# Another order of work on the engines, and six weight loads issued together, in a two-layer RWKV and mixture-of-experts kernel

**Profile.** One profiled execution on the slowest core, in us unless ns is written; L12 is line 12 of the kernel. 1 busy time (PEld: TensorE's weight loads), 2 busy tenths in 40 slices (PEclk: granted clock), 3 DMA queues, 4 the chain that ended last, 5 costly groups with the idle time before them and its releaser, 6 DMA issues. The chain is left out here.

```text
span 600.7 us, 8204 instructions
## 1 busy us (share of the span) xinstructions
PE 481.6 (80%) x2744; PEld 376.5 (63%) x2744; DVE 299.4 (50%) x618; ACT 218.9 (36%) x486; POOL 197.8 (33%) x201
## 2 busy tenths in 40 slices
PE   6933995777995899999996879989999857694961
PEld 3721794775995673487784745367779746593960
DVE  2498799200433145588955477469874471000001
ACT  3142414625581433752442131653234311132430
POOL 1000007753337463032231003565432204456340
PEclk9575997878997797999999666999999955677895
DMA  8000016364557453044402012535654034656534
GB/s 261 1 1 0 2 40 230 121 142 161 170 183 252 129 149 88 1 157 142 127 9 72 0 35 84 175 97 156 176 159 126 9 106 159 201 160 177 168 113 140
DMA packets 35241, 70.29 MB, mean 117 GB/s; under 512 B 6162, under 2 KB 19206, under 8 KB 35200
## 3 DMA queue, kind: packets, MB, share of 16 engines
q1 hardware_dynamic: 25152, 57.43, 30.1%
q0 software_dynamic: 5888, 10.25, 7.2%
q10 hardware_dynamic: 4160, 2.10, 1.2%
HBM read 62.40 MB, written 9.18 MB: 119 GB/s over the span
## 5 line engine op out<-in xcount | busy, mean ns | idle before, releaser
L466 POOL DMA_INDIRECT xg<-h_rows,source x92 | 95.9, 1042 | 203.8 <-DVE source L1290 150.9
L475 POOL DMA_INDIRECT y_rows<-ys,dest x92 | 98.4, 1070 | 173.6 <-ACT ys L605 155.3
L857 PE MATMUL PP<-w_ring,hid 128*128 128x128 f32 x736 | 105.2, 291 | 27.4 <-ACT hid L596 20.3
L857 PEld LDWEIGHTS PP<-w_ring,hid 128*128 128x128 f32 x736 | 95.9, 202 | 36.0 <-issue 31.0
L842 PE MATMUL PP<-xs,w_ring 128*128 128x128 f32 x736 | 104.9, 297 | 4.0 <-issue 2.4
L842 PEld LDWEIGHTS PP<-xs,w_ring 128*128 128x128 f32 x736 | 99.3, 212 | 11.0 <-issue 8.6
L605 ACT ACTIVATE ys<-PP,slot_gate 128x128 f32<-128x128 f32 x92 | 34.1, 372 | 96.3 <-PE PP L857 70.6
L592 ACT ACTIVATE hid<-PP,b1q 128x128 f32<-128x128 f32 x184 | 51.3, 379 | 29.9 <-PE PP L842 21.7
L1302 DVE TENSOR_TENSOR arena<-arena 128x512 f32<-128x512 f32 x8 | 5.5, 690 | 106.9 <-DMA arena<-y_rows 95.9
L596 ACT ACTIVATE hid<-PP 128x512 f32<-128x512 f32 x46 | 27.3, 597 | 55.0 <-PE PP L842 27.6
L974 PE MATMUL PP<-arena,consts 128*128 128x512 f32 x64 | 33.7, 611 | 0.8 <-DVE arena L1362 0.5
(11 more groups left out here) (193 smaller groups left out, 706.5 us busy)
## 6 DMA issues: line engine op xcount, KB each, us to landing
w_ring<-experts_dram SPq DMA_DIRECT2D x92, 512.0 KB
arena<-y_rows SPq DMA_DIRECT2D x16, 256.0 KB
h_rows<-htok ACTq DMA_DIRECT2D x4, 512.0 KB
xg<-h_rows,source POOLq DMA_INDIRECT x92
y_rows<-ys,dest POOLq DMA_INDIRECT x92
x<-x_t_dram SPq DMA_DIRECT2D x4, 256.0 KB, 5.3
out_t_dram<-x SPq DMA_DIRECT2D x4, 256.0 KB, 3.5
H<-wmod_dram SPq DMA_DIRECT2D x2, 384.0 KB, 6.2
```

Of the source, the lines that this page charges most:

```text
L466: pool.indirect_dma_start(xg[:, n % XG, :], None, h_rows[h], bass.IndirectOffsetOnAxis(source[:, h % 2, q:q + 1], 0)).then_inc(s_xg[n % XG ...
L475: pool.indirect_dma_start(y_rows[h], bass.IndirectOffsetOnAxis(dest[:, h % 2, q:q + 1], 0), ys[:, n % YR, :], None, bounds_check=TOPK * T ...
L857: last = pe.matmul(ps, hid[:, n % HID, c * P:(c + 1) * P], w_ring[:, n % WR, FH + c * P:FH + (c + 1) * P], start=(c == 0 and h >= NB), sto ...
```

**Timings so far.**

- runs: 600.13, 601.23, 606.91 us, median 601.23
- the profiled execution's own time: 602.57 us
- its span, first to last instruction: 600.7 us
- TensorE matmul busy: 481.6 us (80%)
- VectorE busy: 299.4 us (50%)
- ScalarE busy: 218.9 us (36%)
- GpSimd busy: 197.8 us (33%)
- mean granted TensorE clock: 0.844 of full speed
- DMA: 70.29 MB, mean 117 GB/s

**Reference program.**

```python
h = layernorm(x) * (1 + ca) + sa
x = x + ga * L0_attn(h)          # RWKV-4: k, v, r products, a running maximum, two scans over time, a quotient
h = layernorm(x) * (1 + cb) + sb
x = x + gb * L0_ffn(h)           # softmax over 8 experts, top 2, gelu(h @ W1[e] + b1[e]) @ W2[e] + b2[e]
# second layer, with its own modulation
h = layernorm(x) * (1 + ca) + sa
x = x + ga * L1_attn(h)          # RWKV-6: five mixed inputs, projections, S = d*S + k*v over time, group norm, gate
h = layernorm(x) * (1 + cb) + sb
x = x + gb * L1_ffn(h)           # the same routing, silu(h @ W1[e]) @ W2[e]
```

**Change tried.**

`ORDER` gets new strings for all four engines; the streams, the instructions and the waits in them stay as they are, except for one: the wait in `first_w` is gone, so that a half's first six loads are issued one after the other in every half. Between the two programs most line numbers move down by one, since the table is a line longer and two lines of `first_w` are gone.

```diff
     "POOL":
-        "g23 s23 g23 s23 g20 s5 g3 s18 g12 s2 g4 s g7 s20",
+        "g10 s g2 s2 g2 s3 g3 s2 g3 s2 g2 s g s12 g20 s g3 s22 g20 s3 g3 s20 g20 s3 g3 s20",
...
     "DVE":
-        "a2 m2 a m2 a2 b a15 b a b2 a b a2 b2 a b a5 b20 a47 b4 a3 b4 a b a3 b2 a b40 e b3 e2 b e b4",
...
@@ -406,8 +407,6 @@
             def first_w(h):
                 sp.wait_ge(s_expert, h + 1)
                 for q in range(WR):
-                    if q == 2 and h != 1:
-                        sp.wait_ge(s_xt, NQ * h + 1)
                     load_w(h, q)
```

More of the change, by code:

```diff
@@ L70 @@
     "POOL":
-        "g23 s23 g23 s23 g20 s5 g3 s18 g12 s2 g4 s g7 s20",
+        "g10 s g2 s2 g2 s3 g3 s2 g3 s2 g2 s g s12 g20 s g3 s22 g20 s3 g3 s20 g20 s3 g3 s20",
     "ACT":
[13 rows of a table removed]
[13 rows of a table added]
     "DVE":
-        "a2 m2 a m2 a2 b a15 b a b2 a b a2 b2 a b a5 b20 a47 b4 a3 b4 a b a3 b2 a b40 e b3 e2 b e b4",
+        "a2 m2 a m2 a2 b a8 b a7 b a b5 a b a2 b a b a5 b17 a44 b a2 b2 a b a b a2 b4 a b4 a3 b2 a b33 e b2 e "
+        "b e b3 e b5",
 }
```

**Outcome.** Run time went down by 1.1%.

The changed kernel takes 598.84 us in the median of 20 runs (590.97 to 606.48), the kernel before 603.02 us in the median of 20 beside it (597.38 to 606.91). The ratio is 0.9893, with a 95% interval of 0.9861 to 0.9924. The profiled execution took 596.91 us, its span is 595.1.

What follows compares the result with a forecast made beforehand. No engine was taken to bound the whole: VectorE before the first routing, TensorE in B's projections and state stage, hand-overs in halves 0 and 3. Terms summed to -10.0 us, giving 591 us; range 580 to 606, the forecast's own 585 to 598.

Steps and rivals of the forecast that it cites:

- unnamed waits: Waits given to no engine, 10.3 us in half 0, 18.1 in half 3; three quarters expected again, half 3 gaining 4.5.
- Part 1: VectorE ahead of the first routing: three steps of B moved ahead make `source` about 4.5 us later, between 0 and 4.7.
- Part 2: Half 0: first gather meets six loads, products reordered; half ends at 181, -2 us together with the later `source`.
- Part 3: Half 1: first products slip between A's first projections, +1 us on the way to A's state stage, 0 to its end.
- Part 4: Layer norms with A and B alternating, -2 us (0 to twice that); B's projections, -4 us (0 to -4.5).
- Part 5: B's state stage to layer norm 3: four more products in the stage, fewer behind it; net -1 us, -3 to +2.7.
- Routing 3: B's second routing: two transposes of sums now stand ahead of the turned copies, +1 us, between 0 and +2.
- Part 6: Half 3: first gather meets six loads, +1.5 us (0 to +2.8); a quarter of the unnamed waits goes, -4.5 (0 to -18).
- The rule of the Trainium skill: DMA engines alternate between queues by packet: a gather beside six loads would be only some 0.4 us late, sum about 3 lower.
- slower rival: Six loads shut out the first gathers of halves 0 and 3, and the unnamed waits all return: 609 us, chance 0.11.
- no change: Unnamed waits all return, full state stage costs +2.7, projections give nothing, layer norms -2: 603 us, chance 0.30.
- The waits vanish: Unnamed waits of halves 0 and 3 belong to the old order's hand-overs and all go: 577 us, chance 0.14.

Runs made afterwards that it cites:

- new_from_half1: Changed kernel with the order of before up to the end of half 1 and the new order from there on: 607.30 us, ratio 1.0004.
- loads_only: Kernel before with only the wait behind the second load of a half's first six removed, old order kept: 600.8 us, ratio 0.9895.

**Why the prediction was right or wrong.**

The forecast, 591 us, is 8 below the median of 598.84, inside the range of 580 to 606. By the profiled executions it said -10.0 us and got -5.7. "Faster by over 1%" stands at the edge: the ratio says 1.1%, the medians 0.7% and 1.0%. That the time fell into the range is in part luck: 8.5 of the 10.0 us came from two terms, the projections (-4) and the unnamed waits (-4.5), that gave nothing, and the layer norms gave 8.1 where I had 2. Step by step, the first two profiles unless said:

- **What bounds the kernel:** TensorE's 27% was read as a share of the span, but the chain of the earlier trace rows covers only the time from 318 us on, and TensorE holds 60% of it. What bounds each stage was read from the windows, and does not rest on it.
- **Part 1, `source` +4.5:** mis-sized. It moved by +0.9. The bound 0, an earlier first scan, was named and not taken, though the earlier trace rows rest on a stage with 3.24 us of idle VectorE at its start. By the traces the order costs 2 to 3.5 us from A's first wrvk matmul on; the rest is how the first matmuls run.
- **Part 2, half 0:** the mechanism and the sum were right, the terms not. The first turn came 5.5 us after the gather, as half 1's rows said; from gather to end it forecast 181 - 95.7 = 85.3 and took 85.4 (84 to 87 in all traces with the new order there). The group was turned sooner (101.6, not 109), but 0.6 started 20.3 us behind it, not 16.5, which cancels. From there 17 blocks took 55.1 us, where 2.8 a block and three quarters of the waits made 55.5. But "parts 1 and 2 together -2" is -5.2 at the half's end, and only -1.8 at A's state stage, which hangs on VectorE.
- **Part 3:** A's way to the stage got no +1, the stage itself +0.6.
- **Part 4, -2 and -4:** the sum, -7.1, was near, the parts were not. The layer norms gave -8.1, outside the bounds of 0 and -4.6, by estimate some 6 by the order and 2 with the clock: the rows of half 1 land sooner, so that its sums no longer hold the layer norm, and this more than the alternation of A and B decides, as new_from_half1 shows, where they landed late. The projections gave nothing: 47.6 us from routing to first products instead of 46.7, although two table loads went, not one (the earlier trace rows lack the one at 394.74). I had counted the table loads as if each lay on the path, with TensorE busy for 42.51 of 47 us in the same row.
- **Part 5, -1 (at most +2.7):** wrong. +3.5 in this profile and +8.5 in others, for the four products of 0.9 us that I had counted and set against room that was not there, and for a wait ahead of 2.4 that the order of before does not meet in any trace; why was not shown. The 11.9 us to the routing stayed 11.8: the products taken out there had cost nothing. Routing 3, +1, was +0.6.
- **Part 6:** the first turn came 3.9 us later, not 2.8, and "the second group's own wait takes half back" was too little: behind the gather the first products of 3.4 start at 27.1 us before, at 24.4 in loads_only and at 20.8 in the changed kernel, so more than all of it comes back. The unnamed waits, -4.5, were +3.9 on the chain: they belong to indirect transfers, which the change leaves, so "I take three quarters" had no ground. The half was 1.9 us shorter all the same, since the six loads take 2.6 us off the old order too. How much the pairs and the higher clock (0.84, 0.78 before) gave was not taken apart.
- **The rule of the Trainium skill** ("DMA: Bandwidth & Descriptors", section "Queues, rings and completion order"): with loads_only against before, traces alike up to the gather, six loads made the first turn 3.2 us later, not the 0.4 of the estimate. Turn-taking by packet alone does not give that. The slower rival fell with it: no first turn of half 0 or 3 came over 8 us after `source` (behind six loads 6.1 to 7.1 in half 3 and 5.7 to 7.9 in half 0).
- **The rivals:** "no change" was right on Part 5 (full state stage) and on the unnamed waits, wrong on the layer norms. "The waits vanish" was wrong, as they are no hand-over of the old order.
- **The signs:** 0.6 started before 130, and fewer tables were loaded; `source` (91.7, not 94 to 96) did not fit. Against the end of half 1 B's state stage started only 1.6 us earlier (76.4 us behind it, 78.0 before), not 5 to 8: half 1 itself ended 6.8 us sooner. Of the signs of being wrong one came, the state stage of 57.0 us, over 55.

The size of the gain is the sum of stages with both signs: +1.0 (start), -2.8 (to A's state stage), +0.6, -7.1, +3.5, +0.5, -1.9, +0.7 (the end) = -5.5 of the span's -5.6.

**What to carry over.**

Products that are filled into a full stage cost their own time there, and give it back only if something behind the stage waits for them: ask of each step taken forward who is late for it. An order tuned as a whole can't be taken in pieces: behind sums of transferred rows placed ahead of a norm VectorE stood 7 to 9 us as soon as the half that fed them ended later, and the stretch was 6 to 8 us longer. When one execution differs from the next by 1%, compare stages over many traces, and count idle time that belongs to no engine as a cost with a cause: look what another engine issues in that time.

**What was not expected.**

- Indirect scatters from GpSimd beside TensorE cost half 3 about 15 of 81.5 us: with plain ones it took 66.4. TensorE's matmuls are recorded as ended while their consumers wait 2 to 6 us, mostly at the same steps in each execution.
- The same 16 matmuls at the program's start took 3.65 us in one execution and 2.03 in another; windows 10 to 30 us show granted clocks of 0.59 and 1.00 for the same kernel, before, whose first gather was at 91.2 both times.
- Two executions with a like start stay together: before and loads_only agree within 0.3 us over 290 us. So it seems that the scatter of 1% in the runs is made at a few places, and is not noise along the way.
